# Two value projections placed earlier at the end of an attention step

**Trace summary.** The page is one execution under the profiler, slowest core; times in us unless marked ns, Lnnn a source line. Parts: engine busy times, 40 slices in busy tenths (PEclk is TensorE's granted clock), DMA queues, the critical chain, the costliest instruction groups (busy, mean ns, idle before and its releaser), DMA issues.

```text
span 710.3 us, 14668 instructions
## 1 busy us (share of the span) xinstructions
PE 587.0 (83%) x4416; PEld 441.6 (62%) x4416; DVE 483.1 (68%) x1712; ACT 329.3 (46%) x709; POOL 414.0 (58%) x643
## 2 busy tenths in 40 slices
PE   5867998998988889889988779988999999999000
PEld 4543655755656556557555458777889999998000
DVE  4455776786866857867867455486766777777495
ACT  2302364453453443543545245557566777776000
POOL 5421453535965947938838256546676666656375
PEclk9978999999999999999999899999999999999655
DMA  5364407528257165274289333335595555552795
GB/s 167 94 129 95 108 13 167 163 61 183 65 119 164 58 150 122 71 164 103 82 162 352 106 93 92 118 102 172 183 292 172 170 166 147 172 161 66 283 411 187
DMA packets 65502, 104.53 MB, mean 147 GB/s; under 512 B 13544, under 2 KB 52407, under 8 KB 65041
## 3 DMA queue, kind: packets, MB, share of 16 engines
q1 hardware_dynamic: 48673, 73.96, 39.5%
q0 software_dynamic: 11840, 24.98, 10.1%
q10 hardware_dynamic: 4912, 4.65, 2.1%
HBM read 60.21 MB, written 44.95 MB: 148 GB/s over the span
## 4 chain that ended last, share of the span: by engine, by line
PE 46%; DVE 16%; POOL 10%; issue 6%; ACT 3%; DMA 3%; ACTq 0%; SPq 0%; POOLq 0%; DVEq 0%
PE ex L836 13%; PE pv L844 7%; PE pv L613 4%; PE work L816 4%; POOL expert_rows L1516 3%; PE work L649 3%; PE mx L836 3%; DMA yc<-results 3%; DVE nmax L1172 2%; PE work L629 2%; PE work L681 2%; POOL rstd L1549 2%; PE ex L599 2%; DVE nmax L1175 2%; POOL P L1527 1%
## 5 line engine op out<-in xcount | busy, mean ns | idle before, releaser
L1600 POOL DMA_INDIRECT results<-scaled,place_i x108 | 105.5, 977 | 60.3 <-issue 42.4
L895 ACT ACTIVATE P<-ex 128x742 f32<-128x742 f32 x128 | 100.8, 787 | 43.9 <-PE ex L601 43.1
L1516 POOL DMA_INDIRECT expert_rows<-n,row_i x96 | 101.8, 1061 | 20.5 <-issue 19.2
L836 PE MATMUL ex<-rowsT,w_now 128*128 128x128 f32 x816 | 108.7, 276 | 3.4 <-ACT rowsT L1017 1.4
L836 PEld LDWEIGHTS ex<-rowsT,w_now 128*128 128x128 f32 x816 | 99.1, 192 | 6.2 <-issue 4.3
L1527 POOL TENSOR_SCALAR_AFFINE_SELECT P<-P 128x256 f32<-128x256 f32 x128 | 52.8, 412 | 62.5 <-ACT P L895 61.4
L1172 DVE TENSOR_REDUCE nmax<-mx 128x1 f32<-128x371 f32 x128 | 68.8, 538 | 20.3 <-PE mx L584 19.9
L844 PE MATMUL pv<-w,hidden 128*128 (+1 forms) x264 | 79.4, 383 | 2.5 <-DVE scaled L1413 1.6
L1017 ACT ACTIVATE rowsT<-work 128x256 f32<-128x256 f32 x132 | 50.5, 383 | 47.8 <-PE work L816 47.8
L1034 ACT ACTIVATE w_now<-w 128x512 f32 x108 | 67.4, 624 | 7.4 <-PE ex L836 6.8
L1549 POOL TENSOR_TENSOR rstd<-mv,neg_half 128x1 f32<-128x1 f32 (+1 forms) x48 | 27.9, 582 | 58.2 <-DVE mv L1246 56.4
(11 more groups left out here) (209 smaller groups left out, 1286.3 us busy)
## 6 DMA issues: line engine op xcount, KB each, us to landing
rows<-expert_rows SPq DMA_DIRECT2D x108, 134.5 KB
yc<-results SPq DMA_DIRECT2D x24, 512.0 KB, 11.0
qk_scratch<-qkp SPq DMA_DIRECT2D x16, 576.0 KB, 3.9
Qs<-qk_scratch SPq DMA_DIRECT2D x96, 96.0 KB, 3.2
w<-w_in SPq DMA_DIRECT2D x3, 2176.0 KB
Ks<-qk_scratch SPq DMA_DIRECT2D x16, 288.0 KB, 4.8
Ks<-qk_scratch SPq DMA_DIRECT2D x16, 192.0 KB, 5.2
expert_rows<-n SPq DMA_DIRECT2D x24, 128.0 KB
```

The lines of the kernel that those rows point to most:

```text
L836: mm = pe.matmul(hid_place(j)[:, units], w, rowsT[:, j % 2, 128 * c:128 * (c + 1)], start=(c == 0), stop=(c == KC - 1))
L895: nc.scalar.activation(P[:, h % 8, :, :], ex[:, :, 0:T], ACT.Exp).then_inc(exp_done, 1)
L1516: nc.gpsimd.indirect_dma_start(out=expert_rows, out_offset=bass.IndirectOffsetOnAxis(ap=row_i[0:ROWS[t], n:n + 1], axis=0), in_=n2[0:ROWS[ ...
L1600: nc.gpsimd.indirect_dma_start(out=results, out_offset=bass.IndirectOffsetOnAxis(ap=place_i[:, u:u + 1], axis=0), in_=scaled[:, u, :], in_ ...
```

**Timings so far.**

| what | value |
|---|---|
| time, median of 3 runs | 711.91 us (711.0 to 712.35) |
| profiled execution: its own time, its span | 712.04 us, 710.3 us |
| granted PE clock over the span | 0.944 of full speed |
| PE matmul busy | 587.0 us (83%) |
| DVE busy | 483.1 us (68%) |
| POOL busy | 414.0 us (58%) |
| ACT busy | 329.3 us (46%) |
| chain that ended last, by engine | PE 46%, DVE 16%, POOL 10%, issue 6%, ACT 3%, DMA 3% |

**Reference program.**

```python
h = relu(window(x) @ tok_W.T + tok_b); h = batch_norm(h)
...
qkv = layernorm(h) @ attn_W + attn_b
q, k, v = split(qkv)                     # 16 heads, 16 wide
scores = where(mask, k @ q.T / 4, -10000.0)
prob = softmax(scores, axis=keys)
combined = prob.T @ v
h = h + combined @ out_W + out_b
...
h = h + moe(layernorm(h)) + shared(layernorm(h))
```

**Change tried.** On PE the first tile of the values' projection is issued ahead of the transposes of the last group's raw values, and the second ahead of the output's projection; the third stays behind the output's projection. The list `WORK`, and with it the bank that each unit takes and the evacuation that it waits for, follows the new order. The lists of ACT, DVE, POOL and SP are unchanged: ACT still evacuates raw values, first values, the two halves of `oT`, and then the second and third values.

```diff
-           ("onorm", 3, "E"), ("v", 0, "F"), ("ot", 0, "E"), ("ot", 1, "E")] + [("out", t, "E") for t in range(NT)] + [("v", 1, "F"), ("v", 2, "F")])
+           ("v", 0, "F"), ("onorm", 3, "E"), ("ot", 0, "E"), ("ot", 1, "E"), ("v", 1, "F")] + [("out", t, "E") for t in range(NT)] + [("v", 2, "F")])
...
                 if X:
                     weigh_values(3)
+                if F:
+                    project_v(0)
                 if beside:
                     slot(AFTER_HEADS + 1)
                 if X:
                     transpose_raw(3)
-                if F:
-                    project_v(0)
                 if M and not X:
                     maxima_scores(m, H - FIRST_MAXIMA + 1)
...
                 if X:
                     transpose_o(1)
+                if F:
+                    project_v(1)
                 if X:
                     for t in range(NT):
                         if beside:
                             slot(AFTER_HEADS + 4 + t)
                         project_out(t)
                 if F:
-                    project_v(1)
                     if M and not X:
                         maxima_scores(m, H - FIRST_MAXIMA + 2)
                     project_v(2)
```

**After the run.** Slower: a run takes 1.8% more time than it did.

The changed kernel takes 725.51 us (median of 6 runs, 725.16 to 726.8) beside 712.83 us for the kernel before (6 runs, 711.0 to 715.35): a ratio of 1.0176, 95% interval 1.0156 to 1.0195, slower by 12.7 us. The profiled execution took 725.16 us and its span is 723.4 us, 13.1 us more than that of before.

The account below looks back on a forecast made before the run. The prediction took the chain of waits through ACT, the output's projection and DVE, not PE's throughput, to bound the stage. Its terms, +2.0 us and about -0.5 us, summed to +1.5 us: 713.4 us, range 711.8 to 714.6.

Parts of the forecast that it names:

- the later DVE chain: Five step ends: output's projection starts about 0.4 us later, DVE's chain and the next convolution move as much; +2.0 us.
- The sixth step end: Step end followed by a step without a convolution: PE's earlier finish counts there, about -0.5 us.

**Why the prediction was wrong.**

**What was forecast.** That the output's projection would start about 0.4 us later, because the second values' projection waits for a PSUM bank and then holds PE; that the DVE chain behind it, and the next step, would move by as much; that PE's earlier arrival at the next step would be of no use in five steps and save 0.5 us at the sixth; in all +1.5 us, 713.4 us. The measured median is 725.51 us. The way was right, but it came from the later DVE chain alone, which is the smaller part of the loss; the larger part was not in the forecast.

**What held.** That PE waits at the second head for DVE's chain, and not the reverse, held. The output's projection started 0.33 us later, counted from the end of the last weighted values, and DVE reached the maxima 0.57 us later, counted from the end of the normalised output: 0.24 us of it by the projection, 0.33 us by slower and later operations of DVE. With both projections moved and the clock held up by idle-time matmuls, the five steps took 2.42 us more than before; the forecast for them was +2.0 us. The nearness is luck in part. The steps grew by 0.40, 0.29, 0.58, 0.57 and 0.58 us, and at the step start of the timelines, the third, 0.33 us of the delay are the slower DVE operations, which were not foreseen.

**The step that failed.** The next convolution was taken to move by the delay and to run as fast as before, and PE's earlier arrival was put at no cost, without a reason. It does cost. PE comes to the first scores 1.28 us sooner behind the start of the output's projection (3.70 us in place of 4.98), and DVE lets it go on 0.25 us later on the same count (7.62 in place of 7.37). So PE's idle time at the second head grows from 0.54 to 2.07 us. About 1 us after PE took up work again, its clock fell from the 2.4 GHz level to the 1.2 GHz level: the granted clock averaged 0.52 over the next 3.5 us. In the same step start, from the end of that wait to the second convolution tile, PE needed 6.91 us (233.44 - 226.53) where it had needed 5.29 us (226.70 - 221.41): 1.62 us of that step's loss, beside the 0.57 us by which DVE came later.

**The main cause, shown.** Most of the loss is PE's clock: PE comes early to the next step, stands idle for 2 us in one piece, and the work behind runs at half clock. With the same order of the projections and 14 matmuls without use in place of the idle time, the clock stayed at 1.00, the first convolution tile took 2.32 us again in place of 3.20, and the kernel took 716.68 us, a ratio to the kernel before of 1.0061 (1.0041 to 1.0082) in place of 1.0176. Those steps took 9.14 us less, split over the five as 1.57, 1.68, 1.60, 1.46 and 2.83 us. In the traces the low clock thus makes 9.14 of the 11.56 us by which the five steps grew, and the later DVE chain 2.42 us. The Trainium skill, page "TensorE: Matmul & The Clock Gate", section "HAM oscillation — how this bites in real kernels", tells of a loop in which each wait of PE, there for a DMA, leaves the next tile's work on a cold clock. The trace agrees as to the work behind the wait, here a wait for DVE: its granted clock was 0.52, while the wait itself and the first 1 us of work behind it had 1.00.

**Which half did it.** With the first projection alone moved, the kernel took 712.5 us, ratio 0.9974 (0.9954 to 0.9993): it fills the wait for ACT's copy, starts the output's projection 0.17 us sooner behind the last weighted values (3.84 in place of 4.01 us), and leaves PE's arrival at the next step where it was. With the second alone moved it took 727.27 us, ratio 1.0194 (1.0163 to 1.0226), with the same 2.07 us wait and a clock of 0.55 behind it. The change as a whole thus has the second move's loss; what the first takes off it is too small to be told from these times (ratio 1.0176, 1.0156 to 1.0195, with both).

**The sixth step end.** The forecast took 0.5 us off there, because the next step has no convolution. This term failed too: PE waits for DVE's maxima at the second head there as in the other steps, 2.07 us in place of 0.54, and takes them up 7.63 us behind the start of the output's projection in place of 7.37 (383.46 - 375.83, 370.71 - 363.34). The granted clock behind that wait was 0.51, from 384.6 to 388.0 us. From that start of the output's projection to the end, the kernel took 347.57 us with the change and 346.96 us before; with the first projection alone moved it was 347.78 us, so that 0.6 us lies within what this part varies by.

**What stays open.** Why DVE needed 0.33 us more between the first residual and the maxima was not tried. The trace shows that POOL's masks and stores now lie beside these operations, since PE and ACT deliver the first head sooner. The operation that forms the third part of the maxima, with two inputs in SBUF, makes 0.17 us of it: it took 0.47 us beside a store of POOL, 0.30 us before, and 0.31 us with the first projection alone moved. The Trainium skill, page "SBUF — State Buffer", section "SBUF: two separate sides", says that DVE and POOL share one pair of ports, and that of a DVE operation with two SBUF inputs and a POOL operation that reads SBUF the one that starts first has the pair to its end, while the other stands. The rows fit that only in part: the DVE operation was slower, but it ended at 226.02 us, ahead of the store that had begun first (225.24 to 226.28 us), and no run takes it apart.

**What to carry to other kernels.**

Filling PE's idle time at one place does not shorten a step if another engine's chain sets the pace: here the idle time came back at the next place where PE waits for that engine, and the one wait of 2.07 us cost more than the shorter ones before, since the clock fell behind it. Before moving PE's work ahead of the instruction that feeds the pacing engine, add up by how much PE will be early there and the chain late, and read the granted clock behind waits of that size elsewhere in the trace. The trace of the kernel before has one, early in the execution: a wait of 2.00 us for DVE's maxima, and a granted clock of 0.50 in the stretch soon behind it. The first row has start, duration and idle time before; the second has length, busy time of PE, its loads, DVE, ACT and POOL, then the granted clock, the share of the DMA engines and GB/s:

```profile
45.77 0.22 PE L583 MATMUL mx<-mask_bf,ident_bf 128*128 128x115 bf16 x1 [2.00 <-DVE nmax L1172]
46.40:56.60 10.20, 9.60 (x39) 5.32 (x39) 6.80 (x21) 1.70 (x4) 0.65 (x1) 0.50 0.17 39
```

Of the two moves here, the one to keep is the one that fills a wait without delaying the pacing chain.

**What the runs showed of the hardware.**

At the third of the five step starts the clock fell when PE was already working again (granted 1.00 from 226.5 to 227.5, 0.52 from 227.5 to 231.0), so that the work behind the wait paid, and not the wait. The place of the fall differs: at the second the clock fell only 1.9 us after the wait had ended at 174.49 (1.00 from 174.5 to 176.4, 0.50 from 176.4 to 179.8), and at the fifth it fell about 0.2 us before the wait ended at 330.26 (1.00 from 329.5 to 330.0, 0.53 from 330.0 to 330.5) and stayed at 0.50 until 336.8, twice as long as at the others. That is the step in which the idle-time matmuls gave back 2.83 us.

The waits at the first two step starts, of 1.84 and 1.77 us, were followed by slow first convolution tiles as well (3.02 and 3.95 us), while a wait of 0.55 us behind the idle-time matmuls was not (2.32 us). How much of one slow stretch falls on the convolution and how much on the scores ahead of it differs from step to step, from 2.64 to 4.03 us for the first tile, though the program is the same in each.
